# Interleaving four row maxima with a threshold's tail, and folding a bias row into a matrix product, in an audio tower on one core

**Profile.** One profiled execution on the slowest core, in us unless ns is written; L12 is line 12 of the kernel. 1 busy time (PEld: TensorE's weight loads), 2 busy tenths in 40 slices (PEclk: granted clock), 3 DMA queues, 4 the chain that ended last, 5 costly groups with the idle time before them and its releaser, 6 DMA issues. The chain is left out here.

```text
span 914.3 us, 13217 instructions
## 1 busy us (share of the span) xinstructions
PE 677.6 (74%) x4060; PEld 451.2 (49%) x4060; DVE 621.5 (68%) x2253; ACT 457.8 (50%) x664; POOL 203.4 (22%) x212
## 2 busy tenths in 40 slices
PE   4788679659969969399999998763331898666680
PEld 2354445355555555166575665542210576555460
DVE  3879886868968967697979879864878665441020
ACT  4868448338756746367778777762000332212210
POOL 1000000001000000001010000001003688888876
PEclk9799789779988988699999998886555799787895
DMA  5200000000000000000000000005000154334433
GB/s 158 80 1 1 1 1 2 1 2 13 2 1 13 1 1 13 1 2 13 1 2 13 1 13 1 13 2 155 1 0 20 41 87 73 48 60 67 70 32 29
DMA packets 34859, 23.73 MB, mean 26 GB/s; under 512 B 8246, under 2 KB 31366, under 8 KB 34768
## 3 DMA queue, kind: packets, MB, share of 16 engines
q0 software_dynamic: 11264, 8.40, 6.8%
q1 hardware_dynamic: 23292, 14.28, 5.7%
q10 hardware_dynamic: 212, 0.08, 0.0%
HBM read 14.36 MB, written 8.39 MB: 25 GB/s over the span
## 5 line engine op out<-in xcount | busy, mean ns | idle before, releaser
L544 ACT ACTIVATE front<-ps 128x1024 f32<-128x1024 f32 x128 | 127.8, 1026 | 38.4 <-PE ps L791 15.0
L641 ACT ACTIVATE front<-front,minus_tau 128x256 f32<-128x256 f32 x256 | 108.7, 497 | 68.9 <-DVE minus_tau L1128 67.8
L544 ACT ACTIVATE back<-ps 128x1024 f32<-128x1024 f32 x72 | 73.8, 1025 | 119.7 <-PE ps L915 105.0
L824 PE MATMUL ps<-ident,front 128*128 128x128 f32 x512 | 78.1, 303 | 50.9 <-ACTq L643 23.6
L452 POOL CROSS_LANE_REDUCE more_all<-more 128x3 int32<-128x3 f32 x32 | 15.2, 474 | 433.3 <-DVEq L1065 433.3
L514 POOL DMA_INDIRECT out_dram<-back x64 | 100.4, 1568 | 24.1 <-issue 23.5
L824 PEld LDWEIGHTS ps<-ident,front 128*128 128x128 f32 x512 | 66.2, 156 | 73.6 <-ACTq L643 39.3
L1046 DVE MATCH_REPLACE8 back<-top,front 128x256 f32<-128x256 f32 x256 | 101.3, 409 | 0.0
L1039 DVE MAX8 top<-front 128x8 f32<-128x256 f32 x256 | 86.8, 411 | 13.9 <-issue 7.7
L1049 DVE MAX8 top<-back 128x8 f32<-128x256 f32 x256 | 86.9, 411 | 2.4
L501 POOL DMA_INDIRECT back<-rows,back x64 | 65.7, 1027 | 74.2 <-issue 70.4
(11 more groups left out here) (170 smaller groups left out, 1027.3 us busy)
## 6 DMA issues: line engine op xcount, KB each, us to landing
back<-in_L_ffn_W_dram SPq DMA_DIRECT2D x16, 256.0 KB
front<-in_x_dram SPq DMA_DIRECT2D x4, 750.0 KB, 4.6
rows<-xn SPq DMA_DIRECT2D x8, 256.0 KB, 2.2
out_dram<-h SPq DMA_DIRECT2D x1, 2048.0 KB, 7.7
back<-rows,back POOLq DMA_INDIRECT x64, 2.6
out_dram<-back POOLq DMA_INDIRECT x64
wqkv<-in_L_attn_W_qkv_dram SPq DMA_DIRECT2D x1, 768.0 KB, 6.2
back<-in_L_ffn_b_dram SPq DMA_DIRECT2D x8, 64.0 KB
```

Source lines behind the costliest of these rows:

```text
L544: a.activation(dst, ps[s][:, 0:cols], func, **kw).then_inc(sems[f"free{s}"], 1)
L641: a.activation(prob[n % 2][:, r, :], sc[n][:, r, :], ACT.Relu, bias=minus_tau[:, n // 2, n % 2 * 4 + r:n % 2 * 4 + r + 1])
L824: last = nc.tensor.transpose(o[:, a_ * 512 + jb * SEQ + it * P:a_ * 512 + jb * SEQ + (it + 1) * P], prob[n % 2][:, 2 * a_ + it, jb * P:(jb ...
```

**Starting point.**

- time, median of 3: 920.19 us (918.42 to 922.3)
- profiled execution: 916.4 us, its span 914.3 us
- mean granted TensorE clock: 0.856 of full speed
- TensorE (PE) busy: 677.6 us, 74%
- VectorE (DVE) busy: 621.5 us, 68%
- ScalarE (ACT) busy: 457.8 us, 50%
- GpSimd (POOL) busy: 203.4 us, 22%

**Reference program.**

```python
feats = jnp.concatenate([jnp.abs(fr), jnp.angle(fr)], axis=-1)      # fr: rfft of patches of 200
h = gelu(feats @ w1 + b1) @ w2 + b2                                 # 4096 tokens x 128
def sparsemax(z):                                                   # rows of 256 scores, 8 heads
    z_sorted = jnp.flip(jnp.sort(z, axis=-1), axis=-1)
    cssv = jnp.cumsum(z_sorted, axis=-1)
    r = jnp.arange(1, n + 1)
    k = jnp.sum(1.0 + r * z_sorted > cssv, axis=-1, keepdims=True)
    tau = (jnp.take_along_axis(cssv, k - 1, axis=-1) - 1.0) / k
    return jnp.maximum(z - tau, 0.0)
h = h + attention(layernorm(h)) @ W_out + b_out
h = h + experts(layernorm(h))                                       # 8 experts, 1024 tokens each
```

**Modification.** In a round, the thresholds of pairs 2, 3 and 0 are each followed by "largest" of another pair. There the first four maxima of that pair now stand one by one between the dependent steps of the threshold, and semaphores that VectorE signals to itself replace the drains; the remaining four maxima follow as before. The table of maxima has two buffers. In the second norm, the first four maxima of pair 2 stand between the variance and the wait for GpSimd's power; in the first norm, the addition of the output bias stands there. The embeddings' bias is no longer added by VectorE: it is a row of the second weight matrix against a row of ones in the remaining hidden units.

```diff
-        b2b = sb("b2b", [P, D])
-        top = sb("top", [P, 8, 16])
+        top = [sb(f"top{i}", [P, 8, 16]) for i in range(2)]
...
-        def layernorm(v, c, tiles, to):
+        def layernorm(v, c, tiles, to, between):
...
             v.tensor_scalar(var_eps[:, :], mv[:, :, 1], EPS, None, ALU.add).then_inc(sems["ve_ok"], 1)
+            between()
             v.wait_ge(sems["rstd_ok"], c.up("rstd_ok"))
...
-            sp.dma_start(b2b[:, :], tok_b2.partition_broadcast(P)).then_inc(sems["tok_w_in"], 16)
+            for _, r1 in HALVES:
+                sp.dma_start(w2t[r1:r1 + 1, MT, :], tok_b2.rearrange("(a d) -> a d", a=1))\
+                    .then_inc(sems["tok_w_in"], 16)
...
-                            last = mm(o[:, at:at + D], hid_r[r0:r1, j % 2 * P:(j % 2 + 1) * P],
-                                      w2t[r0:r1, MT, :], start=False, stop=(j % 2 == 1))
+                            last = mm(o[:, at:at + D], hid_r[r0:r1 + 1, j % 2 * P:(j % 2 + 1) * P],
+                                      w2t[r0:r1 + 1, MT, :], start=False, stop=(j % 2 == 1))
...
+            v.memset(hid_r[:, :], 1.0)
...
-            def largest(d, jobs):
-                for u in range(2):
+            def largest(d, jobs, heads=(0, 1)):
+                for u in heads:
                     emptied(jobs[u])
                 v.sem_inc(sems["held"], 1)
-                v.drain()
-                for r in range(8):
-                    v.max(top[:, r, 0:8], sc[2 * d + r // 4][:, r % 4, :])
+                if 0 in heads:
+                    v.drain()
+                for r in range(4 * heads[0], 4 * heads[-1] + 4):
+                    v.max(top[d % 2][:, r, 0:8], sc[2 * d + r // 4][:, r % 4, :])
...
+            def laced_thresholds(d, after, job):
+                v.drain()
+                for r in range(8):
+                    v.match_replace(sc2[:, r, :], top[d % 2][:, r, 0:8], sc[2 * d + r // 4][:, r % 4, :], LOWEST)
+                v.drain()
+                for r in range(8):
+                    last = v.max(top[d % 2][:, r, 8:16], sc2[:, r, :])
+                last.then_inc(sems["eights_ok"], 1)
+                emptied(job)
+                v.sem_inc(sems["held"], 1)
+                v.max(top[after % 2][:, 0, 0:8], sc[2 * after][:, 0, :])
+                v.wait_ge(sems["eights_ok"], c.up("eights_ok"))
+                v.tensor_tensor_scan(csum...).then_inc(sems["csum_ok"], 1)
+                v.max(top[after % 2][:, 1, 0:8], sc[2 * after][:, 1, :])
+                v.wait_ge(sems["csum_ok"], c.up("csum_ok"))
+                v.scalar_tensor_tensor(cand...).then_inc(sems["cand_ok"], 1)
+                v.max(top[after % 2][:, 2, 0:8], sc[2 * after][:, 2, :])
+                v.wait_ge(sems["cand_ok"], c.up("cand_ok"))
+                v.tensor_reduce(tau[:, d, :], cand[:, :, :], AX.X, ALU.max).then_inc(sems["thr_ok"], 1)
+                v.max(top[after % 2][:, 3, 0:8], sc[2 * after][:, 3, :])
+                v.wait_ge(sems["thr_ok"], c.up("thr_ok"))
+                v.tensor_tensor(above[:, :], top[d % 2][:, :, 15], tau[:, d, :], ALU.is_gt)
+                v.drain()
+                v.tensor_reduce(more[:, d, 0:2], above[:, :].rearrange("p (u r) -> p u r", r=4), AX.X, ALU.max)
+                v.tensor_reduce(more[:, d, 2:3], above[:, :], AX.X, ALU.max)
+                v.drain().then_inc(sems["more_ok"], 1)
...
                     if step == "largest":
-                        largest(n, [jobs[kind, u], jobs[kind, u + 1]])
+                        largest(n, pair(n), (1,) if n == begun else (0, 1))
+                    elif step == "thresholds" and following == "largest":
+                        begun = after
+                        laced_thresholds(n, after, pair(after)[0])
...
-                        second_norm(t - 1)
-                    elif step == "embeddings":
-                        embeddings(jobs["emb", 1], t + 2)
+                        begun = 2
+                        second_norm(t - 1, lambda: largest(2, pair(2), (0,)))
                     elif step == "first norm":
-                        first_norm(t + 2)
+                        first_norm(jobs["emb", 1], t + 2)
...
-            def embeddings(job, t):
-                tiles = h[:, ds(t * 4, 4), :]
+            def first_norm(job, t):
+                tiles = emb[:, :].rearrange("p (j d) -> p j d", d=D)
                 emptied(job)
                 v.sem_inc(sems["held"], 1)
-                v.tensor_tensor(tiles, emb[:, :].rearrange("p (j d) -> p j d", d=D),
-                                b2b[:, :].unsqueeze(1).to_broadcast([P, 4, D]), ALU.add)
-
-            def first_norm(t):
-                tiles = h[:, ds(t * 4, 4), :]
-                layernorm(v, c, tiles, xn).then_inc(sems["xn_ok"], 1)
-                v.drain()
-                v.tensor_tensor(tiles, tiles, bob[:, :].unsqueeze(1).to_broadcast([P, 4, D]), ALU.add)
+                def kept():
+                    v.tensor_tensor(h[:, ds(t * 4, 4), :], tiles, bob[:, :].unsqueeze(1).to_broadcast([P, 4, D]), ALU.add)
+                layernorm(v, c, tiles, xn, kept).then_inc(sems["xn_ok"], 1)
```

More of the change, by code:

```diff
@@ L86 @@
          ("thresholds", 3), ("largest", 0), ("settle", 3), ("thresholds", 0),
-         ("largest", 1), ("settle", 0), ("thresholds", 1), ("residual", 0), ("settle", 1), ("embeddings", 0),
-         ("first norm", 0)]
+         ("largest", 1), ("settle", 0), ("thresholds", 1), ("residual", 0), ("settle", 1), ("first norm", 0)]
 STEPS_BEFORE = tuple((s, d) for s in ("largest", "thresholds", "settle") for d in (0, 1))
@@ L97, in steps @@
                               or "next" in skip and (step, n) in STEPS_BEFORE
-                              or "emb" in skip and step in ("embeddings", "first norm")))]
+                              or "emb" in skip and step == "first norm"))]
 def walk(c, plan, skip=()):
@@ L340, in audio_tower @@
                  "mag_ok", "ratio_ok", "atan_ok", "feat_ok", "ve_ok", "rstd_ok", "xn_ok",
-                 "xn2_ok", "relu_ok", "tau_ok", "more_ok", "anymore_ok", "rows_out",
+                 "xn2_ok", "relu_ok", "tau_ok", "more_ok", "eights_ok", "csum_ok", "cand_ok", "thr_ok", "anymore_ok", "rows_out",
                  "mx_in", "mx_ok", "ex_in", "ex_ok", "sm_in", "sm_ok", "pr_ok", "round_ok",
@@ L755, in attention_round @@
                         if plan is FIRST:
-                            t_.wait_ge(sems["tok_w_in"], 16 * 5)
+                            t_.wait_ge(sems["tok_w_in"], 16 * 6)
                         o = slot(job)
@@ L1045, in thresholds @@
                 for r in range(8):
-                    v.match_replace(sc2[:, r, :], top[:, r, 0:8], sc[2 * d + r // 4][:, r % 4, :], LOWEST)
+                    v.match_replace(sc2[:, r, :], top[d % 2][:, r, 0:8], sc[2 * d + r // 4][:, r % 4, :], LOWEST)
                 v.drain()
                 for r in range(8):
-                    v.max(top[:, r, 8:16], sc2[:, r, :])
+                    v.max(top[d % 2][:, r, 8:16], sc2[:, r, :])
                 v.drain()
@@ L1053, in thresholds @@
                                      seg16[:, :, :].rearrange("p r n -> p (r n)"),
-                                     top[:, :, :].rearrange("p r n -> p (r n)"), 0.0, ALU.mult, ALU.add)
+                                     top[d % 2][:, :, :].rearrange("p r n -> p (r n)"), 0.0, ALU.mult, ALU.add)
                 v.drain()
@@ L1059, in thresholds @@
                 v.drain()
-                v.tensor_tensor(above[:, :], top[:, :, 15], tau[:, d, :], ALU.is_gt)
+                v.tensor_tensor(above[:, :], top[d % 2][:, :, 15], tau[:, d, :], ALU.is_gt)
[6 more added lines that the diff above has]
+                for r in range(8):
+                    v.match_replace(sc2[:, r, :], top[d % 2][:, r, 0:8], sc[2 * d + r // 4][:, r % 4, :], LOWEST)
+                v.drain()
[6 more added lines that the diff above has]
+                v.wait_ge(sems["eights_ok"], c.up("eights_ok"))
+                v.tensor_tensor_scan(csum[:, :, :].rearrange("p r n -> p (r n)"),
+                                     seg16[:, :, :].rearrange("p r n -> p (r n)"),
+                                     top[d % 2][:, :, :].rearrange("p r n -> p (r n)"), 0.0, ALU.mult, ALU.add)\
+                    .then_inc(sems["csum_ok"], 1)
+                v.max(top[after % 2][:, 1, 0:8], sc[2 * after][:, 1, :])
+                v.wait_ge(sems["csum_ok"], c.up("csum_ok"))
+                v.scalar_tensor_tensor(cand[:, :, :], csum[:, :, :], -1.0, inv16[:, :, :], ALU.add, ALU.mult)\
+                    .then_inc(sems["cand_ok"], 1)
+                v.max(top[after % 2][:, 2, 0:8], sc[2 * after][:, 2, :])
[3 more added lines that the diff above has]
+                v.wait_ge(sems["thr_ok"], c.up("thr_ok"))
+                v.tensor_tensor(above[:, :], top[d % 2][:, :, 15], tau[:, d, :], ALU.is_gt)
                 v.drain()
@@ L1135, in attention_round, with pair @@
                     ahead.append(v.mark_branch_hint_location())
```

(43 more changed lines are left out.)

**Effect.** Run time went down by 1.1%.

The changed kernel took 907.83 us (median of 4 runs, 907.34 to 914.03) beside 919.31 us for the kernel before (4 runs, 917.55 to 922.3). The ratio is 0.989, 95% interval 0.9845 to 0.9936: about 11 us faster.

What follows compares the result with a forecast made beforehand. VectorE and nearly-as-full TensorE were each taken to bound part of the attention rounds; savings of 14, 9 and 8 us made about 31 us, half counted on the path, about 15 us, giving 904 us, range 890 to 915 us.

Steps and rivals of the forecast that it cites:

- About 31 us of VectorE's list: Attention rounds and their norms: total time predicted to leave VectorE's work, 14 us from thresholds, 9 and 8 us from norms.
- An interleaved threshold: VectorE's threshold steps filled with maxima: four filled steps save about 0.16 us each, a threshold 0.6 us.
- The second norm: Wait for GpSimd filled by maxima: 1.1 us less in each of seven rounds, 8 us.
- the first was put at 1.5 us: First norm: embeddings' bias addition goes, other bias moves into GpSimd wait; about 1.5 us in six rounds, 9 us.
- I count half of it on the path: Of about 31 us taken from VectorE, about 15 us shorten the kernel, since TensorE is nearly as full.
- The reason given for the loss: TensorE is 80% busy or more between 389 and 549 us and will soon be what VectorE waits for.
- one wait of 10.2 us for the attention output: VectorE's single wait in the profile before, cited beside ScalarE's 48.3 us of waits for thresholds.
- The way to the other side: Settles: four maxima cover GpSimd's reply, 0.5 us returns at 22 settles, norms' savings fall into slack; about 928 us; slower 0.07.
- the interleaving's 14 us: Attention rounds: saving on VectorE predicted from 22 interleaved thresholds together, some 14 us.

**Why the prediction was right, and which size was off.**

**Main cause.** The change shortened VectorE's list, the work that it does in a fixed order, by 4.2 us in a full round (55.5 to 51.3 us where, with TensorE's work cut, VectorE waited for nobody). That makes 25.2 us over six such rounds, and with 2.2 us in the last one 27.4 us. Of that, 10.9 us reached the last settle (the step that hands a pair's threshold to ScalarE) and 8.8 us the last output of the attention; the timed difference is 11.5 us. The rest was lost because VectorE sets the pace only in part of the attention. The three rounds in which thresholds needed Newton refinement gave 8.7 of their 12.6 us. The three rounds in between took 170.2 us before and after: TensorE was busy there for all but 0.24 us of the first two and for the first half of the third. The last round gave 2.2 us, but 1.9 us of that were lost behind its last settle, where TensorE's granted clock was 0.87 in the mean and not 1.00 as before.

Two pairs of kernels test this. With refinement taken out of both kernels the change was worth 1.5 us by the medians instead of 11, and 0.1 us in the traces up to the attention's last output. With part of TensorE's products taken out of both it was worth 16.5 us, and 18.3 us in those traces. Both pairs moved the way that this cause asks for.

The Trainium skill, page "Perfetto Trace Analysis", section "Optimization Strategy", says that a kernel can have several regimes in which the most contended engine differs. The traces here agree: in one round TensorE was busy for 57.06 of 57.3 us and VectorE for 47.90 us, in another VectorE for 58.27 of 75.9 us and TensorE for 55.74 us.

**"About 31 us of VectorE's list": nearly right.** Three of the 22 interleaved thresholds lie ahead of the six rounds, so about 29 us of the forecast compare with the 27.4 us put together above. An interleaved threshold was put at 0.6 us less and measured 0.65 us. The second norm was put at 1.1 us and gave 1.2 us; the first was put at 1.5 us and gave 1.1 us. There GpSimd's power took 1.01 us while VectorE stood idle, and 1.47 us while VectorE added the bias beside it, so moving the addition into the wait lengthened the wait by 0.46 us.

**"I count half of it on the path": the step that was mis-sized.** The share was 40% up to the last settle (10.9 of 27.4 us) and 32% up to the attention's end (8.8 us), and the time was 907.8 instead of 904 us. The reason given for the loss, that VectorE would soon wait for TensorE, was right in the main, and the trace shows the waits. Those for scores and embeddings, which ScalarE copies from TensorE's results, grew in the rounds from 4.4 us (4.0 and 0.4) to 17.7 us (9.6 and 8.1), 13.3 us more. Idle time before the settles grew by 3.2 us (10.57 to 13.73 us), of which about 1.7 us already stand in the new list of 51.3 us. Together that is about 14.8 us of the 16.5 us (27.4 less 10.9) that did not come through; the rest is not traced to one wait. Part of the waiting was built in by the change: the threshold of one pair now stops in its middle until ScalarE has copied the next pair's scores, up to 2.6 us at a time. The prediction also took one wait of 10.2 us for the attention output as a sign of how the rounds run; it lies behind the last settle, at 622 us.

**The way to the other side.** After the change only four maxima stand between a threshold's end and the settle that needs GpSimd's reply. The prediction feared that they would no longer cover the reply, that 0.5 us would come back at 22 settles, and that the time would be about 928 us. That sum does not come out: 11 us more than before would be 931 us, and with the interleaving's 14 us counted the list would still be shorter. Measured were the 3.2 us at 19 settles: where nothing else is waited for, the settle now follows the last maximum after 0.07 to 0.19 us, where before it overlapped it by 0.08 us. The fear named a real cost and overstated it threefold.

**What stays open.** The interleaving alone took 914.81 us, with an interval of its ratio that touches no difference (0.9944 to 1.0002). In its trace the last settle came after 3.94 us of idle time, where the other kernels have about 1.6 us. The branch that decides on a refinement ended 2.37 us before that settle, where it ends 0.46 to 0.97 us before the others behind the first; in between, DMA queue 14, which the page calls "instruction", moved 8 KB (608.56 us). The first settle of each of the eight traces looks the same, 2.8 to 3.1 us behind its branch with such a transfer in between. That points to the loading of code, some 2 us that the interleaving itself does not cost, but no run tests it. Whether the change also moved the start is not settled either: the first settle came between 99.1 and 104.0 us in four profiles with the old norm and between 100.8 and 106.1 us in four with the new one. Why the clock fell behind the last settle is open too.

**What to carry to other kernels.**

Before shortening one engine's list, ask round by round which engine the others wait for: a microsecond saved counts only until the next engine is full. A pair of kernels, with and without the change, under one altered condition (the suspected lateness removed, or the rival engine relieved) shows this better than the change's own time. Independent instructions between dependent steps remove the gaps of drains, but an instruction drawn ahead brings its own inputs' arrival into the chain that it is put into.

**What the runs showed of the hardware.**

A GpSimd operation on 128x4 elements took longer beside a VectorE addition whose two inputs lie in SBUF, the on-chip memory. GpSimd's timeline, before, with VectorE idle beside it:

```profile
415.73 1.01 POOL L445 TENSOR_TENSOR rstd<-var_eps,minus_half 128x4 f32<-128x4 f32 x1 [3.88 <-DVE var_eps L358]
```

and after, in the first norm (VectorE adding the bias beside it) and the second (VectorE taking maxima):

```profile
413.40 1.47 POOL L446 TENSOR_TENSOR rstd<-var_eps,minus_half 128x4 f32<-128x4 f32 x1 [3.33 <-DVE var_eps L356]
418.08 1.01 POOL L446 TENSOR_TENSOR rstd<-var_eps,minus_half 128x4 f32<-128x4 f32 x1 [3.21 <-DVE var_eps L356]
```

In all eight first norms of the changed kernel it took 1.38 to 1.48 us, and 1.01 us in every second norm: the maxima, with one input, cost GpSimd nothing. The Trainium skill, page "SBUF — State Buffer", section "SBUF: two separate sides", says that VectorE and GpSimd share a pair of ports which a VectorE instruction with two SBUF inputs takes for its whole length, while a GpSimd operation that reads SBUF waits. The trace agrees that GpSimd is held up: 0.46 us more beside an addition of 0.69 us.

The spectra at the start cost 7 us more in the profiled execution after than in the one before. TensorE's first products with the basis, the same work in both, before:

```profile
14.54 3.80 PE L728 MATMUL ps<-front 101*101 101x512 f32 x8 [1.74 <-issue]
```

and after:

```profile
14.66 7.03 PE L729 MATMUL ps<-front 101*101 101x512 f32 x8 [1.74 <-issue]
```

The granted clock reads 1.00 from 14 to 20 us in both, so this record does not explain the first 3 us. Another 3 us it does: from 46 to 50 us it was 1.00 before and 0.50, the lower level of 1.2 GHz, after, when TensorE had stood still for 2.30 us ahead of this work. The kernel before had a stretch at 0.50 too, from 24 to 30 us, where such a group of eight products took 6.88 us; the next group of the changed kernel took 5.34 us. The timed runs of both kernels spread by about 7 us, so a difference of this size at the start can belong to the run alone.
